# Cross-attention: context split one step ahead, residual normalised out of PSUM, keys' low parts behind eight maxima

## The chip, the core and the metric

The kernel runs on one core of a Trainium2 chip. The metric is the time on the device in microseconds (us), median of several runs; lower is better.

## The reference, cut to what matters

One decoder block: a delta-rule attention layer, a cross-attention layer and a feed-forward layer, each followed by residual and layernorm. Only the second is touched. There are 16 batches, 256 rows of x, 256 rows of context, 16 heads of 32.

```python
def _L0_xattn_ref(q, k, v, Wq, bq, Wk, bk, Wv, bv, Wo, bo):
    qh = (q @ Wq + bq).reshape(B, LQ, HEADS, D_K).transpose(0, 2, 1, 3)
    kh = (k @ Wk + bk).reshape(B, LKV, HEADS, D_K).transpose(0, 2, 1, 3)
    vh = (v @ Wv + bv).reshape(B, LKV, HEADS, D_K).transpose(0, 2, 1, 3)
    scores = jnp.einsum('bhqd,bhkd->bhqk', qh, kh) * scale
    attn = jax.nn.softmax(scores, axis=-1)
    out = jnp.einsum('bhqk,bhkd->bhqd', attn, vh)
    concat = out.transpose(0, 2, 1, 3).reshape(B, LQ, D_MODEL)
    return concat @ Wo + bo
...
x = _layernorm(x + _L0_xattn_ref(x, ctx_512, ctx_512, ...), axis=-1)
```

## The kernel before

The three layers run one after the other; in the second, a step handles one batch b, and its tail projects keys, values and queries of batch b + 2 and takes the row maxima of batch b + 1. Every fp32 operand of a projection is split into a high part (ScalarE rounds it to fp32r) and a low part (VectorE or GpSimd subtracts), and TensorE makes three passes. A step begins with 16 heads of scores, which ScalarE exponentiates; GpSimd adds the two chunks of four heads (`both_chunks`), TensorE weighs the values and sums the weights, and VectorE normalises (`normalize`). Then come the projections, with two heads of scores for the maxima between each two of them, and the output projection. One DMA queue, SyncE's, issues everything in program order: the keys' parts of b + 2 (12 transfers), the next x, then the maxima of b + 1, which the next step's first scores need. PSUM banks 4 and 5 hold in turn the keys' projection, the weighted sums of two groups and the output projection.

Of the kernel before, what the change touches and what calls it, by code (L numbers as in the profile page):

```python
# [90 lines left out]
def plus(b, n):  # L91
    return (b[0], b[1] + n)
# [1052 lines left out]
def cross_layer(nc, io):  # L1145
# [9 lines left out]
    with ctx:  # L1155
# [120 lines left out]
        @block.sync  # L1276
        def _(sp):
            def load_weight(i):
                _, source, kt, st = pieces[i]
                sp.dma_start(st.rearrange("p (k n) -> p k n", k=kt), source.rearrange("(k p) n -> p k n", p=P)).then_inc(w_in[i], 16)  # L1280

            def load(b, par):
                after(sp, cx_los, b, back=1)
                sp.dma_start(cx[:, :, :], io["ctxt"][index(b)].rearrange("(k p) t -> p k t", p=P)).then_inc(cx_in[par], 16)

            def load_x(b, par):
                after(sp, x_bo, b, back=2)
                sp.dma_start(xr[par][:, :, :], io["x1"][index(b)].rearrange("(c p) d -> p c d", p=P)).then_inc(xr_in[par], 16)

            def stack(dst, row, src, j):  # L1290
                return dst[row:row + DH, j::GH, :].bitcast(F32), src[j * DH:(j + 1) * DH, :, :].bitcast(F32)

            def stack_keys(b, par):
                after(sp, st_mm, b, back=2)
                stand_alone(sp)
                after(sp, k_los, b)
                for j in range(GH):
                    for row, src in ((HI_K, k_hi), (LO_K, k_lo), (HI_K2, k_hi)):
                        to, frm = stack(kst[par], row, src, j)
                        sp.dma_start(to, frm).then_inc(kst_in[par], 16)  # L1300

            def stack_queries(b, par):
                after(sp, q_los, b)
                for j in range(GH):
                    for row, src in ((HI_K, q_hi), (LO_K, q_hi), (HI_K2, q_lo)):
                        to, frm = stack(qst[par], row, src, j)
                        sp.dma_start(to, frm).then_inc(qst_in[par], 16)

            def stack_maxes(b, par):
                after(sp, m_los, b)  # L1310
                for i, src in enumerate((m_hi, m_lo)):
                    sp.dma_start(qst[par][ROW_MAX + i:ROW_MAX + i + 1, :, :].bitcast(F32), src[:, :].bitcast(F32)).then_inc(max_in[par], 16)

            def store(b, par):
                after(sp, x2_s, b)
                sp.dma_start(io["x2"][index(b)].rearrange("(c p) d -> p c d", p=P), x2[par][:, :, :]).then_inc(x2_out[par], 16)

            for par in range(2):
                sp.sem_inc(x2_out[par], 16)

            load_weight(0)
            load((0, 0), 0)
            load_x((0, 0), 0)
            load_weight(1)
            sp.dma_start(ident[:, :], io["masks"][:, 0, :]).then_inc(small_in, 16)
            sp.dma_start(bk[:, :], io["bk2"]).then_inc(small_in, 16)
            sp.dma_start(bq[:, :], io["bq2"]).then_inc(small_in, 16)
            load_weight(2)
            load((0, 1), 1)
            load_x((0, 1), 1)  # L1330
            load_weight(3)
            load_weight(4)
            sp.dma_start(consts[:, :], io["consts"]).then_inc(late_in, 16)
            sp.dma_start(bv[:, :], io["bv2"]).then_inc(late_in, 16)
            sp.dma_start(bo[:, :], io["bo2"].partition_broadcast(P)).then_inc(late_in, 16)
            sp.dma_start(ones[:, :], io["ones"]).then_inc(late_in, 16)
            stack_keys((0, 0), 0)
            stack_queries((0, 0), 0)
            stack_keys((0, 1), 1)
            stack_maxes((0, 0), 0)  # L1340
            load_x((0, 2), 0)

            def step(b, par, ahead, behind):
                if ahead > 1:
                    load(plus(b, 2), par)
                if ahead:
                    stack_queries(plus(b, 1), 1 - par)
                if behind:
                    store(plus(b, -1), 1 - par)
                if ahead > 1:  # L1350
                    stack_keys(plus(b, 2), par)
                if ahead > 2:
                    load_x(plus(b, 3), 1 - par)
                if ahead:
                    stack_maxes(plus(b, 1), 1 - par)

            far_steps(sp, step)
            store((B // 2 - 1, 1), 1)
            for par in range(2):
                sp.wait_ge(x2_out[par], 16 * (B // 2 + 1))  # L1360

        @block.tensor
        def _(pe):
# [77 lines left out]
            def weigh(b, par, g, newest):  # L1441

                after(pe, exps, b, GH * (g + 1))
                after(pe, vs, b)
                if g >= 2:
                    after(pe, outs, b, g + 1, 1)
                    after(pe, xt_los, newest)
                else:
                    after(pe, y_s, b, 4, 1)
                for c in range(NC):  # L1450
                    for j in range(GH):
                        h = GH * g + j
                        last = pe.matmul(bank[4 + g][j * DH:(j + 1) * DH, 0:L], v[par][:, c, h * DH:(h + 1) * DH],  # L1453
                                         pt[:, h % SLOTS, c * L:(c + 1) * L], start=c == 0, stop=c == NC - 1)
                last.then_inc(av_mm.sem, 1)
# [97 lines left out]
        def _(act):  # L1553
# [71 lines left out]
                values((0, 1), 1, c)  # L1625
            act.wait_ge(w_los, 5)
            max_high((0, 0), True)

            def step(b, par, ahead):
                nb, np_, mb_ = plus(b, 1), 1 - par, plus(b, 2)  # L1630
                for h in range(H2):
                    exponent(b, h)
                    if h == GH and ahead > 1:
                        x_high(mb_)
                    if h == GH + 2 and ahead > 1:
                        context_high(mb_, par)
                    if h == H2 - 1:
                        out_high(b, 0)
                out_high(b, 1)
                out_high(b, 2)  # L1640
                if ahead > 1:
                    high(mb_, par, k_mm, 4, bk, k_hi, k_his, kst_in)
                out_high(b, GROUPS - 1)
                if ahead > 1:
                    for c in range(NC):
                        values(mb_, par, c)
                    high(mb_, par, q_mm, 0, bq, q_hi, q_his, qst_in)
                if ahead:
                    max_high(nb)

            batch_pairs(act, step)

        @block.vector
        def _(dve):
# [46 lines left out]
            def residual(b, par, c):  # L1701
                after(dve, wo_mm, b, c + 1)
                after(dve, x_bo, b, c + 1)
                dve.tensor_tensor(x2[par][:, c, :], bank[4 + c][:, :], x2[par][:, c, :], ALU.add).then_inc(y_s.sem, 1)
                after(dve, y_s, b, 3 * c + 1)
                dve.bn_stats(stats[:, c, :], x2[par][:, c, :]).then_inc(y_s.sem, 1)
                after(dve, y_s, b, 3 * c + 2)
                stand_alone(dve)
                dve.bn_aggr(mv[:, c, :], stats[:, c, :]).then_inc(y_s.sem, 1)  # L1709

            def normed(b, par, c):
                after(dve, rss, b, 2 * c + 2)
                dve.tensor_scalar(x2[par][:, c, :], x2[par][:, c, :], mv[:, c, 0:1], rs[:, c, :], ALU.subtract, ALU.mult)\
                   .then_inc(x2_s.sem, 1)

            def weight_low(i):
# [25 lines left out]
            def step(b, par, ahead):  # L1742
# [10 lines left out]

                some(range(0, 2))
                normalize(b, GROUPS - 1)
                some(range(2, 4))
                if ahead > 1:
                    low(mb_, par, k_his, 4, bk, k_hi, k_lo, k_los, kst_in)
                some(range(4, 12))
                if ahead > 1:  # L1760
                    low(mb_, par, q_his, 0, bq, q_hi, q_lo, q_los, qst_in, lambda: some(range(12, 16)))
                else:
# [11 lines left out]
        def _(pool):  # L1774
# [45 lines left out]
            pool.wait_ge(w_los, 5)  # L1820
            pool.wait_ge(bo_set, 1)
            add_bias((0, 0), 0)

            def step(b, par, ahead):
                both_chunks(b, 0)
                if ahead > 1:
                    context_low(plus(b, 2), par)
                for g in range(1, GROUPS):
                    both_chunks(b, g)
                for g in range(GROUPS):  # L1830
                    out_low(b, g)
                if ahead:
                    add_bias(plus(b, 1), 1 - par)
                row_scales(b, 0)
                row_scales(b, 1)

            batch_pairs(pool, step)


def ffn_layer(nc, io):  # L1840
# [344 lines left out]
```

## Time and profile before

| | before |
|---|---|
| median of 3 runs (lowest, highest) | 1931.73 us (1929.4, 1934.31) |
| profiled execution, its span | 1932.71 us, 1930.8 us |
| busy: PE, DVE, ACT, POOL | 1772.0, 1187.7, 698.8, 618.8 us |
| granted clock of TensorE, 892 to 1326 us | 1.00 |
| PE busy in 954 to 1016 us (62 us) | 58.28 us |
| first scores of two neighbouring steps | 982.31 us, 1019.02 us |
| `both_chunks` L1788 on POOL | x64, mean 2383 ns |
| waits of PE for ACT at L1453, 850 to 1400 us | 14.3 us in 15 |
| waits of PE for DVE at L1420, same stretch | 9.4 us in 28 |
| `normed` L1713 on DVE, same stretch | x30, mean 1557 ns |

PE is the matrix engine (TensorE) and PEld its weight loads, DVE is VectorE, ACT is ScalarE, POOL is GpSimd, SPq is SyncE's DMA queue. An idle time stands with the instruction that follows it and with what ended it.

### The profile page before, as it was taken

What the parts mean: (1) busy time and instruction counts of PE and PEld (TensorE: products, weight loads), DVE (VectorE), ACT (ScalarE), POOL (GpSimd) and SP (SyncE); (2) the same over time, 40 slices, a digit from 0 to 9 for tenths busy, and PEclk for the clock granted to TensorE, in tenths of its full rate; (3) what the DMA queues carried; (4) which work ended last, traced back from release to release, by engine and by line L of the source; (5) the groups of instructions that cost most, each with busy time, mean ns of one, the idle gap of its engine ahead of it and who ended that gap; (6) DMA issues with size and microseconds to landing.
All of it is one profiled execution on the core that took longest, in us unless ns stands there. A gap on an engine that the chain in (4) does not pass through costs nothing. (4 is left out here: it accounts for less than half of the span.)

```text
span 1930.8 us, 39280 instructions
## 1 busy us (share of the span) xinstructions
PE 1772.0 (92%) x13736; PEld 1473.0 (76%) x13736; DVE 1187.7 (62%) x2059; ACT 698.8 (36%) x1450; POOL 618.8 (32%) x616
## 2 busy tenths in 40 slices
PE   3999999999999997689999999999769999999998
PEld 2778888888888875667777777777558989889896
DVE  5576777777777763467887887887734232333323
ACT  6444455544444431434434434434331111111111
POOL 3234444444444431234544544544500000000000
PEclk7899999999999997889999999999879999999999
DMA  4111211111111110735355445444160110101010
GB/s 137 22 32 46 56 51 41 41 42 42 41 42 54 44 41 23 204 86 140 105 128 132 112 122 132 118 116 120 40 214 23 43 44 22 43 22 43 22 44 23
DMA packets 165802, 137.68 MB, mean 71 GB/s; under 512 B 65136, under 2 KB 135792, under 8 KB 165744
## 3 DMA queue, kind: packets, MB, share of 16 engines
q1 hardware_dynamic: 165744, 136.93, 25.5%
q8 instruction: 34, 0.56, 0.1%
q14 instruction: 24, 0.20, 0.0%
HBM read 57.70 MB, written 28.31 MB: 45 GB/s over the span
## 5 line engine op out<-in xcount | busy, mean ns | idle before, releaser
L106 PE MATMUL f_bank<-f_xt_hi,f_w 128*128 128x256 f32 x1024 | 292.4, 286 | 1.8 <-DVE f_xt_lo L2050 1.8
L108 PE MATMUL f_bank<-f_xt_hi,f_w 128*128 128x256 f32 x1024 | 290.4, 284 | 0.0
L107 PE MATMUL f_bank<-f_xt_lo,f_w 128*128 128x256 f32 x1024 | 288.7, 282 | 0.0
L2060 DVE TENSOR_SCALAR f_hq<-f_bank,f_b 128x256 fp8e4<-128x256 f32 x128 | 61.7, 483 | 253.0 <-ACT f_hq L2016 252.3
L2016 ACT ACTIVATE f_hq<-f_bank,f_b 128x256 fp8e4<-128x256 f32 x128 | 60.5, 473 | 402.7 <-PE f_bank L108 402.7
L106 PEld LDWEIGHTS f_bank<-f_xt_hi,f_w 128*128 128x128 f32 x1024 | 193.9, 189 | 3.9 <-issue 2.1
L107 PEld LDWEIGHTS f_bank<-f_xt_lo,f_w 128*128 128x128 f32 x1024 | 194.6, 190 | 0.4
L108 PEld LDWEIGHTS f_bank<-f_xt_hi,f_w 128*128 128x128 f32 x1024 | 192.6, 188 | 0.0
L1681 DVE TENSOR_REDUCE c_mx<-c_bank 128x2 f32<-128x512 f32 x256 | 164.4, 684 | 36.6 <-PE c_bank L1420 36.6
L1595 ACT ACTIVATE c_pt<-c_bank 128x512 f32<-128x512 f32 x256 | 134.3, 642 | 92.3 <-PE c_bank L1437 69.4
L2121 POOL TENSOR_SCALAR f_va<-f_mv 128x1 f32<-128x1 f32 x32 | 7.9, 246 | 484.8 <-DVE f_mv L2076 481.9
L1788 POOL TENSOR_TENSOR c_both<-c_pt 128x1024 f32<-128x1024 f32 x64 | 151.5, 2383 | 4.5 <-ACT c_pt L1595 4.5
L1697 DVE RECIPROCAL c_o<-c_bank 128x256 f32<-128x256 f32 x64 | 112.3, 1754 | 30.7 <-PE c_bank L1460 30.4
L1420 PE MATMUL c_bank<-c_kst,c_qst 96*128 96x256 f32 x512 | 102.5, 314 | 14.5 <-DVE c_mx L1681 10.8
L1980 PE MATMUL f_bank<-f_w,f_hq 128*128 128x512 fp8e4 x512 | 113.1, 379 | 1.4 <-DVE f_w L2101 1.4
L1420 PEld LDWEIGHTS c_bank<-c_kst,c_qst 96*128 96x128 f32 x512 | 75.8, 198 | 44.4 <-DVE c_mx L1681 36.9
L1437 PE MATMUL c_bank<-c_qst,c_kst 98*128 98x256 f32 x512 | 92.8, 308 | 10.7 <-ACT c_pt L1595 6.5
L1437 PEld LDWEIGHTS c_bank<-c_qst,c_kst 98*128 98x128 f32 x512 | 70.6, 193 | 38.4 <-ACT c_pt L1595 25.7
L1980 PEld LDWEIGHTS f_bank<-f_w,f_hq 128*128 128x128 fp8e4 x512 | 49.9, 98 | 58.5 <-issue 1.6
L630 ACT ACTIVATE d_tap<-d_xt,d_taps 128x256 f32<-128x256 f32 x192 | 84.5, 498 | 4.7 <-DVE d_acc L802 4.3
L1806 POOL TENSOR_SCALAR c_va<-c_mv 128x1 f32<-128x1 f32 x32 | 8.0, 251 | 238.1 <-DVE c_mv L1709 238.1
L1453 PE MATMUL c_bank<-c_pt,c_v 128*32 128x256 f32 x1024 | 69.2, 388 | 15.4 <-ACT c_pt L1595 15.4
(226 smaller groups left out, 4583.6 us busy)
## 6 DMA issues: line engine op xcount, KB each, us to landing
c_kst<-c_k_hi SPq DMA_DIRECT2D x128, 128.0 KB, 2.4
c_qst<-c_q_hi SPq DMA_DIRECT2D x128, 128.0 KB, 2.5
d_xt<-in_xt SPq DMA_DIRECT2D x16, 518.0 KB, 4.7
d_xn<-in_x SPq DMA_DIRECT2D x16, 512.0 KB, 3.6
x_scratch<-d_xn SPq DMA_DIRECT2D x16, 512.0 KB, 2.8
c_xr<-x_scratch SPq DMA_DIRECT2D x16, 512.0 KB, 3.7
c_kst<-c_k_lo SPq DMA_DIRECT2D x64, 128.0 KB, 2.3
c_qst<-c_q_lo SPq DMA_DIRECT2D x64, 128.0 KB, 2.4
```

Of the source, the lines that this page charges most:

```text
L106: pe.matmul(out, lhi, rhi, start=first, stop=False)
L107: pe.matmul(out, lhi, rlo, start=False, stop=False)
L108: return pe.matmul(out, llo, rhi, start=False, stop=last)
L630: last = act.activation(out, xt[par][:, k, t:t + L], ACT.Copy, scale=taps[:, k, t:t + 1])
L1420: last = pe.matmul(bank[2 + h % 2][:, c * L:(c + 1) * L], qst[par][0:STACK, h, c * P:(c + 1) * P], kst[par][0:STACK, h, :], start=True, st ...
L1437: last = pe.matmul(bank[h % GH][:, c * L:(c + 1) * L], kst[par][0:FULL, h, c * P:(c + 1) * P], qst[par][0:FULL, h, :], start=True, stop=True)
L1453: last = pe.matmul(bank[4 + g][j * DH:(j + 1) * DH, 0:L], v[par][:, c, h * DH:(h + 1) * DH], pt[:, h % SLOTS, c * L:(c + 1) * L], start=c ...
L1595: act.activation(pt[:, h % SLOTS, :], bank[h % GH][:, :], ACT.Exp, scale=SCALE).then_inc(exps.sem, 1)
L1681: dve.tensor_reduce(mx[:, :, h:h + 1].rearrange("p c o -> p (c o)"), bank[2 + h % 2][:, :].rearrange("p (c n) -> p c n", c=NC), AX.X, ALU. ...
L1697: dve.reciprocal(o[:, g, :], bk_[:, L:2 * L]).then_inc(recs.sem, 1)
L1788: pool.tensor_tensor(both[g % 2][:, :, :], chunks[:, :, 0:L], chunks[:, :, L:2 * L], ALU.add).then_inc(boths.sem, 1)
L1980: last = pe.matmul(bank[4 + c][:, :], hq[:, par, m, c * P:(c + 1) * P], w2[:, m, :], start=m == 0, stop=m == MT - 1)
```

## The change

The context of batch b + 3 is split at the end of step b, where that of b + 2 was split in the middle of the exponentials of step b. The residual sum is written back to its PSUM bank, its statistics and the normalisation read it there, and `weigh` waits for the normalisation of the bank. The low parts of the keys come after maxima 0 to 7, where they came after 0 to 3.

```diff
@@ sync @@
             stack_maxes((0, 0), 0)
+            load((0, 2), 0)
             load_x((0, 2), 0)
             def step(b, par, ahead, behind):
-                if ahead > 1:
-                    load(plus(b, 2), par)
+                if ahead > 2:
+                    load(plus(b, 3), 1 - par)
@@ tensor, weigh @@
-                    after(pe, y_s, b, 4, 1)
+                    after(pe, x2_s, b, g + 1, 1)
@@ scalar @@
             max_high((0, 0), True)
+            context_high((0, 2), 0)
...
-                    if h == GH + 2 and ahead > 1:
-                        context_high(mb_, par)
...
                     for c in range(NC):
                         values(mb_, par, c)
+                    if ahead > 2:
+                        context_high(plus(b, 3), 1 - par)
                     high(mb_, par, q_mm, 0, bq, q_hi, q_his, qst_in)
@@ vector @@
-                dve.tensor_tensor(x2[par][:, c, :], bank[4 + c][:, :], x2[par][:, c, :], ALU.add).then_inc(y_s.sem, 1)
+                dve.tensor_tensor(bank[4 + c][:, :], bank[4 + c][:, :], x2[par][:, c, :], ALU.add).then_inc(y_s.sem, 1)
-                dve.bn_stats(stats[:, c, :], x2[par][:, c, :]).then_inc(y_s.sem, 1)
+                dve.bn_stats(stats[:, c, :], bank[4 + c][:, :]).then_inc(y_s.sem, 1)
-                dve.tensor_scalar(x2[par][:, c, :], x2[par][:, c, :], mv[:, c, 0:1], rs[:, c, :], ALU.subtract, ALU.mult)\
+                dve.tensor_scalar(x2[par][:, c, :], bank[4 + c][:, :], mv[:, c, 0:1], rs[:, c, :], ALU.subtract, ALU.mult)\
...
-                some(range(2, 4))
+                some(range(2, 8))
                 if ahead > 1:
                     low(mb_, par, k_his, 4, bk, k_hi, k_lo, k_los, kst_in)
-                some(range(4, 12))
+                some(range(8, 12))
@@ gpsimd @@
             add_bias((0, 0), 0)
-            def step(b, par, ahead):
-                both_chunks(b, 0)
-                if ahead > 1:
-                    context_low(plus(b, 2), par)
-                for g in range(1, GROUPS):
+            context_low((0, 2), 0)
+            def step(b, par, ahead, behind):
+                for g in range(GROUPS):
                     both_chunks(b, g)
                 for g in range(GROUPS):
                     out_low(b, g)
                 if ahead:
                     add_bias(plus(b, 1), 1 - par)
+                if ahead > 2:
+                    context_low(plus(b, 3), 1 - par)
                 row_scales(b, 0)
                 row_scales(b, 1)
```

ScalarE and GpSimd now run their steps through `far_steps`, which peels two steps before and four behind the loop, in place of `batch_pairs`.

## Rows read from the trace of the kernel before

**Rows 1.** Timeline of a step's softmax: start, length, engine, line, operation, idle before.

```profile
987.19 0.72 ACT L1561 ACTIVATE c_cx_hi<-c_cx 128x512 fp32r<-128x512 f32 x1
987.98 1.28 POOL L1780 TENSOR_TENSOR c_cx_lo<-c_cx,c_cx_hi 128x512 fp32r<-128x512 f32 x1
...
991.71 2.06 ACT L1595 ACTIVATE c_pt<-c_bank 128x512 f32<-128x512 f32 x4 [1.35 <-POOL c_both L1788]
...
994.01 1.07 PE L1453 MATMUL c_bank<-c_pt,c_v 128*32 128x256 f32 x16 [1.06 <-ACT c_pt L1595]
```

**Rows 2.** Timeline of the same step's projections, VectorE and TensorE's weight loads.

```profile
1002.30 1.65 DVE L1673 SCALAR_TENSOR_TENSOR c_k_lo<-c_bank,c_bk,c_k_hi 128x256 fp32r<-128x256 f32 x4
...
1004.60 0.30 PEld L1420 LDWEIGHTS c_bank<-c_kst,c_qst 96*128 96x128 f32 x2 [0.71 <-DVE c_mx L1681]
```

**Rows 3.** Timeline of SyncE's queue in the same step.

```profile
1012.00 0.39 SPq L1288 DMA_DIRECT2D c_xr<-x_scratch  x1
1016.07 0.56 SPq L1312 DMA_DIRECT2D c_qst<-c_m_hi  x1
```

More of the change, by code:

```diff
@@ L1649, in step @@
                     max_high(nb)
-            batch_pairs(act, step)
+            far_steps(act, step)
         @block.vector
@@ L1822, in _, with step @@
             add_bias((0, 0), 0)
-            def step(b, par, ahead):
-                both_chunks(b, 0)
-                if ahead > 1:
-                    context_low(plus(b, 2), par)
-                for g in range(1, GROUPS):
+            context_low((0, 2), 0)
+            def step(b, par, ahead, behind):
+                for g in range(GROUPS):
                     both_chunks(b, g)
@@ L1833, in step @@
                     add_bias(plus(b, 1), 1 - par)
+                if ahead > 2:
+                    context_low(plus(b, 3), 1 - par)
                 row_scales(b, 0)
                 row_scales(b, 1)
-            batch_pairs(pool, step)
+            far_steps(pool, step)
 def ffn_layer(nc, io):
```

## The prediction, made before the changed kernel was run

> The change acts in the 14 full steps of cross-attention, one per 36.7 us, and in their stage TensorE never rests for long: what it loses, it loses in two places.
>
> The first is the softmax. ScalarE splits the context between two exponentials for 0.72 us, and GpSimd then spends 1.28 us on its low part between two of its 2.4 us sums. The exponentials wait 1.35 us for GpSimd, and TensorE then waits 1.06 us for them, with some 0.4 us more before the scores [rows 1]. Both pieces move to the projections, where ScalarE idles for 2 to 4 us at a time. That gives back about 1.2 us a step.
>
> The second is VectorE. The keys' low parts take 1.65 us in front of maxima for which TensorE's weight loads then wait 0.71 us [rows 2], and once more for 0.30 us. Behind eight maxima they fall in a stretch where VectorE itself waits for TensorE. The first such wait, behind the fourth normalisation, stays. I take 0.8 us a step.
>
> Against this: the keys' copies start about 3.5 us later with respect to the maxima. Their queue is free after 1012.4 us and the maxima go out at 1016.07 us [rows 3], so 3.7 us of slack are used up, and on the next step's first scores some 0.3 us may come back as a wait.
>
> Normalising out of PSUM lengthens the first of two such instructions a little and takes the second away from its collision with GpSimd's sum; VectorE has time there, and the banks are free before the weighted sums want them. I count nothing.
>
> Sum: 1.2 + 0.8 - 0.3 = 1.7 us a step, times 14 = 24 us, a little less for the steps at the ends: 1909 us.
>
> The strongest way to the other side: the keys' twelve transfers hold up the maxima on the one queue by over 3 us instead of 0.3, which costs more than the 2 us gained, 14 us in all, and ends at 1945 us.
>
> I expect 1909 us, with 1899 to 1922 as the range; faster 0.90, within 0.3% 0.06, slower 0.04.

## The result and the profile after

| | before | after |
|---|---|---|
| median of 4 runs (lowest, highest) | 1932.07 us (1929.4, 1934.31) | 1946.41 us (1944.8, 1950.25) |
| profiled execution, its span | 1932.71 us, 1930.8 us | 1950.25 us, 1948.5 us |
| busy: PE, DVE, ACT, POOL | 1772.0, 1187.7, 698.8, 618.8 us | 1780.7, 1168.9, 698.1, 618.0 us |
| VectorE's normalisation of a row block, 850 to 1400 us, mean | 1557 ns | 795 ns |

The ratio is 1.0078, with a 95% interval of 1.0058 to 1.0097: the changed kernel is slower by 14 us, where 23 us less were forecast. The profiled execution is the slowest of its four, 4 us above the median.

A step of cross-attention can be cut at five points of TensorE's timeline. It begins here where TensorE transposes the row maxima of the next batch; then come the first scores, the weighing of the values of the last four heads (`weigh`), the first scores from which maxima are taken, and the first projection of queries. The piece from the first scores to the last `weigh` is called the softmax below. Worked out from the two timelines, mean of the twelve steps whose maxima's transposes lie between 904.75 and 1307.17 us before, and between 906.91 and 1320.66 us after:

| piece of a step, us | before | after |
|---|---|---|
| maxima's transpose to first scores | 4.40 | 6.18 |
| first scores to last `weigh` (the softmax) | 11.61 | 10.70 |
| last `weigh` to first scores for maxima | 1.43 | 1.43 |
| these to the first projection of queries | 10.06 | 9.78 |
| first projection of queries to the maxima's transpose | 9.07 | 9.63 |
| step | 36.57 | 37.73 |

The softmax did become shorter, by 0.91 us, but the piece in front of it grew by 1.78 us. The waits of TensorE between 850 and 1400 us of the changed kernel say for what (engine, tile and line waited from, what for, us in total, times, longest):

```profile
PE c_bank L1438 <- DMA c_qst<-c_m_lo: 21.2, 13, 2.9
PE c_bank L1421 <- DVE c_mx L1683: 15.0, 21, 1.9
PE c_bank L1454 <- ACT c_pt L1596: 2.6, 7, 0.4
```

The wait for ScalarE at the weighing of values, 14.3 us before, is down to 2.6; a wait of 21.2 us for the DMA of the maxima's low part is new. The timeline of the changed kernel around one such wait (start, length, engine, line, operation, idle before), which answers to [rows 3]:

```profile
985.47 0.61 SPq L1300 DMA_DIRECT2D c_kst<-c_k_hi  x1
...
985.96 0.41 DVE L1691 SCALAR_TENSOR_TENSOR c_m_lo<-c_bank,c_m_hi 16x256 fp32r<-16x256 f32 x1 [0.18 <-ACT c_m_hi L1588]
986.33 0.38 SPq L1288 DMA_DIRECT2D c_xr<-x_scratch  x1
986.77 0.56 SPq L1312 DMA_DIRECT2D c_qst<-c_m_hi  x1
...
987.38 0.58 SPq L1312 DMA_DIRECT2D c_qst<-c_m_lo  x1
...
991.03 1.21 PE L1438 MATMUL c_bank<-c_qst,c_kst 98*128 98x256 f32 x8 [1.33 <-DMA c_qst<-c_m_lo]
```

The maxima are ready at 986.37 us and are issued at 986.77, so the queue itself delays them by only 0.4 us. But x of batch b + 3 was issued 0.44 us ahead of them, where before it was 4.07 us [rows 3]. What that does shows in the DMA view of 868 to 1328 us: operation, count, KB each, median us from issue to landing; before:

```profile
c_xr<-x_scratch SPq DMA_DIRECT2D x12, 512.0 KB, 3.6
...
c_qst<-c_m_hi SPq DMA_DIRECT2D x13, 16.0 KB, 2.1
c_qst<-c_m_lo SPq DMA_DIRECT2D x13, 16.0 KB, 2.1
```

and after:

```profile
c_xr<-x_scratch SPq DMA_DIRECT2D x13, 512.0 KB, 4.3
...
c_qst<-c_m_hi SPq DMA_DIRECT2D x13, 16.0 KB, 3.5
c_qst<-c_m_lo SPq DMA_DIRECT2D x13, 16.0 KB, 3.7
```

16 KB land 1.4 to 1.6 us later. The timeline of the changed kernel where the other two parts act, in the order of [rows 1] and [rows 2]:

```profile
999.34 2.06 ACT L1596 ACTIVATE c_pt<-c_bank 128x512 f32<-128x512 f32 x4 [0.68 <-POOL c_both L1790]
...
1001.65 1.07 PE L1454 MATMUL c_bank<-c_pt,c_v 128*32 128x256 f32 x16 [0.37 <-ACT c_pt L1596]
...
1010.02 0.30 PEld L1421 LDWEIGHTS c_bank<-c_kst,c_qst 96*128 96x128 f32 x2 [1.14 <-DVE c_mx L1683]
...
1013.05 0.62 ACT L1562 ACTIVATE c_cx_hi<-c_cx 128x512 fp32r<-128x512 f32 x1
1013.75 1.29 POOL L1782 TENSOR_TENSOR c_cx_lo<-c_cx,c_cx_hi 128x512 fp32r<-128x512 f32 x1 [0.64 <-ACT c_cx_hi L1562]
1014.01 1.65 DVE L1675 SCALAR_TENSOR_TENSOR c_k_lo<-c_bank,c_bk,c_k_hi 128x256 fp32r<-128x256 f32 x4
...
1016.31 0.30 PEld L1421 LDWEIGHTS c_bank<-c_kst,c_qst 96*128 96x128 f32 x2 [0.16 <-DVE c_mx L1683]
```

The exponentials wait 0.68 us for GpSimd in place of 1.35, and TensorE 0.37 us in place of 1.06. The wait for maxima 2 and 3, which the forecast took to stay as it was, has grown to 1.14 us, since TensorE now arrives sooner and VectorE hardly does. In the kernel before it was 0.58 us: ```profile
1001.84 0.30 PEld L1420 LDWEIGHTS c_bank<-c_kst,c_qst 96*128 96x128 f32 x2 [0.58 <-DVE c_mx L1681]
```

The keys' low parts stand in front of the ninth maximum (number 8, counted from 0) and make TensorE wait again, during the queries.

## The experiments

Each kernel was timed in turns with the kernel before. The pieces are cut as in the table above, mean of the same twelve steps.

### The keys' low parts back behind four maxima

```diff
-                some(range(2, 8))
+                some(range(2, 4))
                 if ahead > 1:
                     low(mb_, par, k_his, 4, bk, k_hi, k_lo, k_los, kst_in)
-                some(range(8, 12))
+                some(range(4, 12))
```

> The changed kernel with one part undone: the keys' low parts again behind four maxima. Theory (the queue): in the changed kernel's trace the keys' last copy is issued at 985.47 us, the next x (512 KB) at 986.33, and the maxima right behind at 986.77, and they take 3.5 us to land where they took 2.1; TensorE then waits up to 2.9 us for them. With the low parts back, the copies are issued some 4 us before the maxima are ready, the landing falls back to 2.1 us and the wait to under 0.2 us. From the maxima's transpose to the first scores: 4.4 us, as before, against 6.0. The softmax keeps its 1.1 us, less of the step stays because VectorE's chain of normalisations begins only 0.4 us sooner: a step of 36.0 to 36.2 us, a time of 1923 to 1927 us. Rival (the split of the context at the end of the step, or the residual held in PSUM, costs the time): the time stays at 1940 us or above.

Measured: 1923.92 us, ratio 0.9946 (0.9929 to 0.9962), within the expected range. The pieces are 4.40, 10.32, 1.43, 10.67 and 9.06 us, a step 35.90. The maxima in its DMA view, same stretch, and its waits of TensorE between 850 and 1400 us:

```profile
c_qst<-c_m_lo SPq DMA_DIRECT2D x13, 16.0 KB, 2.1
```

```profile
PE c_bank L1421 <- DVE c_mx L1683: 19.0, 35, 2.2
...
PE c_bank L1454 <- ACT c_pt L1596: 3.0, 8, 0.4
```

The wait for the DMA is gone, and with it the loss. The two other parts of the change are worth 10 us. Of the 1.29 us that the softmax wins, 0.61 come back between the first maxima and the queries (10.06 to 10.67 us), as a wait for VectorE: 19.0 us in 35 times, against 9.4 us in 28 before.

### The keys' low parts moved alone

The kernel before, with `some(range(2, 8))` and `some(range(8, 12))` around the low parts, and nothing else of the change.

> The kernel before with one part of the change alone: the keys' low parts behind eight maxima. Theory (the queue): from the maxima's transpose to the first scores 5.9 us or more against 4.4, landing of the maxima 3.5 us, the query projections 9.6 us against 9.07 because VectorE's 1.65 us stand in front of the ninth maximum, and 0.9 us won between the first pair of maxima and the query projections; the softmax stays at 11.6 us. A step of 37.8 us, a time of 1946 to 1956 us: the whole loss and more with this part alone. Rival (the other two parts cost the time): 1925 to 1935 us.

Measured: 1953.11 us, ratio 1.0105 (1.0084 to 1.0127); the pieces are 6.13, 11.80, 1.43, 9.17 and 9.63 us, a step 38.16. Its waits of TensorE, 850 to 1400 us:

```profile
PE c_bank L1437 <- DMA c_qst<-c_m_lo: 20.6, 14, 1.9
PE c_bank L1453 <- ACT c_pt L1595: 12.8, 14, 1.1
```

This part alone makes the loss: 0.89 us won before the queries, 0.56 us lost in them, 1.73 us lost in front of the scores and 0.19 us in the softmax.

### x behind the maxima

```diff
-                if ahead > 2:
-                    load_x(plus(b, 3), 1 - par)
                 if ahead:
                     stack_maxes(plus(b, 1), 1 - par)
+                if ahead > 2:
+                    load_x(plus(b, 3), 1 - par)
```

> The changed kernel with two neighbours on SyncE's queue exchanged: the load of x of batch b + 3 (512 KB) behind the maxima's two transfers instead of ahead of them. If it is the 512 KB just ahead that hold the maxima up, their landing falls from 3.5 us to some 2.1 to 2.5 us, their issue comes 0.4 us sooner, and the wait of TensorE for them falls from 1.6 us a step to under 0.5: a time of 1921 to 1929 us. If it is the twelve copies of the keys, still under way, the landing stays above 3 us and the time above 1938 us. If the wait isn't the cause at all, 1946 us.

Measured: 1937.01 us, ratio 1.0016 (1.0005 to 1.0027), between the two forecasts. The piece in front of the scores is back at 4.41 us and the maxima land in 2.1 us, right behind the keys' twelve copies. But the softmax takes 11.76 us. Its waits, 850 to 1400 us:

```profile
PE c_bank L1375 <- DMA c_xr<-x_scratch: 15.9, 13, 1.9
PE c_bank L1421 <- DVE c_mx L1683: 15.4, 21, 2.2
```

Line 1375 is the transposes of x, which follow the first four heads' scores. So the 512 KB are what held the maxima up, not the copies of the keys; and behind the maxima they are late themselves.

### The maxima on a queue of their own

```diff
@@ sync, step @@
-                if ahead:
-                    stack_maxes(plus(b, 1), 1 - par)
@@ scalar @@
+            def stack_maxes(b, par):
+                after(act, m_los, b)
+                for i, src in enumerate((m_hi, m_lo)):
+                    act.dma_start(qst[par][ROW_MAX + i:ROW_MAX + i + 1, :, :].bitcast(F32), src[:, :].bitcast(F32)).then_inc(max_in[par], 16)
...
                 if ahead:
                     max_high(nb)
+                    stack_maxes(nb, np_)
```

The diff is cut: the function's old place under SyncE and its one call ahead of the steps move in the same way.

> The changed kernel with the two transfers of the maxima issued by ScalarE on its own queue right after its high part of them, everything else on SyncE's queue as it was. If the order on the one queue is what delays the maxima, they land in about 2.1 us and TensorE's wait for them goes: 1921 to 1930 us. If it is the 16 DMA engines that are busy with the copies, whichever queue they come from, the landing stays at 3 us or more (the queue of SyncE now runs on to the context and the queries' copies without a stop) and the time stays at 1940 us or above.

Measured: 1959.99 us, ratio 1.0131 (1.0113 to 1.0149), slower than the changed kernel by 14 us, with 6.73 us in front of the scores. Timeline of its two queues at one boundary:

```profile
986.38 0.39 SPq L1288 DMA_DIRECT2D c_xr<-x_scratch  x1
986.43 0.53 ACTq L1585 DMA_DIRECT2D c_qst<-c_m_hi  x1
987.00 0.61 ACTq L1585 DMA_DIRECT2D c_qst<-c_m_lo  x1
987.51 0.38 SPq L1284 DMA_DIRECT2D c_cx<-in_ctxt  x1
988.03 1.26 SPq L1307 DMA_DIRECT2D c_qst<-c_q_hi  x2
...
991.43 1.21 PE L1430 MATMUL c_bank<-c_qst,c_kst 98*128 98x256 f32 x8 [1.70 <-DMA c_qst<-c_m_lo]
```

and the maxima in its DMA view, 868 to 1328 us:

```profile
c_qst<-c_m_lo ACTq DMA_DIRECT2D x12, 16.0 KB, 4.8
c_qst<-c_m_hi ACTq DMA_DIRECT2D x11, 16.0 KB, 4.1
```

Issued beside x and not behind it, the same 16 KB take longer still, 4.1 to 4.8 us. SyncE's queue, which no longer stops for the maxima, also sends the context and the queries' copies sooner (the context 1.1 us behind x, where it was 2.4); how much of the added time is theirs was not separated.

### x ahead of the keys' copies

```diff
+                if ahead > 2:
+                    load_x(plus(b, 3), 1 - par)
                 if ahead > 1:
                     stack_keys(plus(b, 2), par)
-                if ahead > 2:
-                    load_x(plus(b, 3), 1 - par)
```

> The changed kernel with the load of x of batch b + 3 issued ahead of the keys' twelve copies instead of behind them; the low parts of the keys stay behind eight maxima. SyncE's queue sits idle until the low parts are done, so the 512 KB go out some 2.5 us before the copies and are gone long before the maxima. If the x right ahead of the maxima is the cause, the maxima land in 2.1 to 2.5 us, neither they nor x is waited for, and a step is 37.25 us less 1.6 of wait, 35.7 us: 1919 to 1925 us. If the keys' twelve copies hold the maxima up by themselves, the landing stays at 3 us or more and the time at 1935 us or above.

Measured: 1917.32 us, ratio 0.9914 (0.9898 to 0.9931), 2 us below the expected range. The pieces are 4.41, 10.33, 1.43, 9.77 and 9.63 us, a step 35.58. Timeline of SyncE's queue:

```profile
1000.94 0.39 SPq L1288 DMA_DIRECT2D c_xr<-x_scratch  x1
1003.31 0.62 SPq L1300 DMA_DIRECT2D c_kst<-c_k_hi  x1
...
1010.45 0.60 SPq L1300 DMA_DIRECT2D c_kst<-c_k_hi  x1
...
1011.54 0.56 SPq L1312 DMA_DIRECT2D c_qst<-c_m_hi  x1
```

Everything else of the change is in this kernel, the late low parts too. x is now issued 10.6 us ahead of the maxima and 2.4 us ahead of the first copy, on a queue that idles there. The maxima land in 2.1 us right behind the keys' copies, and the change is faster by 0.86%.

### The context split alone

The kernel before with the context split one step ahead, and nothing else of the change.

> The kernel before with one part of the change alone: the context split one step ahead. The prediction counted nothing for the normalisation out of PSUM. If that is right this takes as long as the change without its move of the keys' low parts (1923.9 us): 1922 to 1926 us, the softmax at 10.1 to 10.5 us in a step. If the normalisation out of PSUM carries part of the 10 us won there, by letting VectorE or GpSimd into the next softmax sooner, this takes 1927 to 1932 us.

Measured: 1923.32 us, ratio 0.9949 (0.9932 to 0.9965); the pieces are 4.40, 10.39, 1.43, 10.61 and 9.06 us, a step 35.89. That is the time of the kernel that had the normalisation out of PSUM as well (1923.92 us).

### The profile page after: what moved, and what is told of

Same layout as the page of the kernel before. It is cut to its first block and busy times, and to the rows that moved or that the text cites. A ratio compares the mean times of both kernels' runs of the same rounds, so it can differ in the third digit from the quotient of the medians.

```text
span 1948.5 us, 39143 instructions
## 1 busy us (share of the span) xinstructions
PE 1780.7 (91%) x13736; PEld 1481.8 (76%) x13736; DVE 1168.9 (60%) x2059; ACT 698.1 (36%) x1450; POOL 618.0 (32%) x616
## 5 line engine op out<-in xcount | busy, mean ns | idle before, releaser
L1683 DVE TENSOR_REDUCE c_mx<-c_bank 128x2 f32<-128x512 f32 x256 | 165.0, 686 | 30.4 <-PE c_bank L1421 30.4
L1596 ACT ACTIVATE c_pt<-c_bank 128x512 f32<-128x512 f32 x256 | 132.1, 636 | 103.1 <-PE c_bank L1438 93.3
L1790 POOL TENSOR_TENSOR c_both<-c_pt 128x1024 f32<-128x1024 f32 x64 | 151.5, 2382 | 33.4 <-ACT c_pt L1596 32.7
L1421 PE MATMUL c_bank<-c_kst,c_qst 96*128 96x256 f32 x512 | 102.8, 314 | 19.4 <-DVE c_mx L1683 16.1
L1421 PEld LDWEIGHTS c_bank<-c_kst,c_qst 96*128 96x128 f32 x512 | 76.9, 198 | 46.7 <-DVE c_mx L1683 38.1
L802 DVE TENSOR_TENSOR d_acc<-d_acc,d_tap 128x512 f32<-128x512 f32 x96 | 75.3, 785 | 7.3 <-ACT d_tap L630 6.2
L1454 PE MATMUL c_bank<-c_pt,c_v 128*32 128x256 f32 x1024 | 70.2, 393 | 4.1 <-ACT c_pt L1596 3.2
```

The source lines that it names most:

```text
L802: dve.tensor_tensor(acc[:, ks, :], acc[:, ks, :], tap[n % 2][:, :, :], ALU.add).then_inc(conv.sem, 1)
L1421: last = pe.matmul(bank[2 + h % 2][:, c * L:(c + 1) * L], qst[par][0:STACK, h, c * P:(c + 1) * P], kst[par][0:STACK, h, :], start=True, st ...
L1596: act.activation(pt[:, h % SLOTS, :], bank[h % GH][:, :], ACT.Exp, scale=SCALE).then_inc(exps.sem, 1)
L1683: dve.tensor_reduce(mx[:, :, h:h + 1].rearrange("p c o -> p (c o)"), bank[2 + h % 2][:, :].rearrange("p (c n) -> p c n", c=NC), AX.X, ALU. ...
L1790: pool.tensor_tensor(both[g % 2][:, :, :], chunks[:, :, 0:L], chunks[:, :, L:2 * L], ALU.add).then_inc(boths.sem, 1)
```

## Why the prediction was wrong

**The main cause.** The change moved the keys' low parts later, and so the keys' twelve copies and what stands behind them on the one DMA queue. The load of the next x, 512 KB, was now issued 0.44 us ahead of the maxima where it had been 4.07 us ahead. The maxima's 16 KB landed in 3.5 to 3.7 us where they had taken 2.1, and TensorE waited for them at the start of a step, 21.2 us in 13 times between 850 and 1400 us. With that one load issued ahead of the keys' copies, and all else of the change kept, the kernel took 1917.3 us against 1946.4 us: the place of this one load cost 29 us, and turned a gain of 15 into a loss of 14. With the low parts put back instead, the maxima again landed in 2.1 us and the kernel took 1923.9 us; the low parts moved alone cost some 20 us (1953.1 us, ratio 1.0105).

**Forecast: the context's split gives 1.2 us a step back.** Right in mechanism, mis-sized in what reaches the end. The softmax (first scores to the last weighing of values) went from 11.61 to 10.39 us with this part alone, a gain of 1.22 us. But 0.55 us of it came back between the first scores for maxima and the queries (10.06 to 10.61 us), where TensorE waits for VectorE's maxima: 17.8 us in 35 times between 850 and 1400 us, against 9.4 us in 28. VectorE's chain of normalisations, which these maxima follow, starts only 0.5 us sooner (the first reciprocal 7.65 us after the first scores in the mean of twelve steps, against 8.17). Net 0.68 us a step, and 9 us in all: 1923.3 against 1932.6 us.

**Forecast: the keys' low parts behind eight maxima give 0.8 us.** 0.89 us were won before the queries, measured with this part alone. The forecast took VectorE to be idle behind the eighth maximum. It is, but for less than the 1.65 us of the low parts, as the timeline of the kernel before shows (start, length, idle before in brackets):

```profile
1007.43 1.29 DVE L1681 TENSOR_REDUCE c_mx<-c_bank 128x2 f32<-128x512 f32 x2 [0.99 <-PE c_bank L1420]
1009.35 1.29 DVE L1681 TENSOR_REDUCE c_mx<-c_bank 128x2 f32<-128x512 f32 x2 [0.63 <-PE c_bank L1420]
```

The piece from the first projection of queries to the maxima's transpose went from 9.07 to 9.63 us. The net was 0.33 us and not 0.8.

**Forecast: 0.3 us come back because the maxima start late.** This is the step that failed. The queue's time was counted in issues alone. By that count twelve copies and a load end 0.4 us after the maxima are ready, which is what the trace shows (986.37 to 986.77 us). What the load moves was not counted. Its 512 KB take 4.3 us to land, so they were still under way when the maxima were issued 0.44 us behind them, and the piece in front of the first scores grew by 1.78 us, six times the 0.3. Another 0.37 us are in the softmax: 10.70 us in the changed kernel, 10.33 us with the load out of the way. Most of it goes with TensorE's clock, which fell at some of the waits: of the twelve steps, three were granted 0.84 to 0.86 of full speed in the softmax, which took 11.51 us in their mean, and nine were granted 1.00 and took 10.44 us. That is an estimate of 0.27 of the 0.37 us. The windows view of the changed kernel (stretch, length, busy us and count of PE, PEld, DVE, ACT and POOL, granted clock, DMA share, GB/s):

```profile
868.00:874.00 6.00, 5.39 (x25) 3.96 (x23) 4.04 (x9) 0.38 (x1) 0.79 (x2) 1.00 0.85 219
874.00:880.00 6.00, 4.82 (x32) 4.37 (x36) 3.17 (x7) 3.84 (x8) 2.92 (x3) 0.72 0.91 221
```

The kernel before was granted 1.00 in both stretches. In the changed kernel the mean of 0.72 mixes the two levels, 2.4 and 1.2 GHz, in the 6 us in which a wait of 1.79 us ended. The lower level also followed the waits of 2.87, 1.70 and 1.84 us; behind the other nine, of 1.28 to 1.57 us, the clock stayed at 1.00. After the rest of 2.87 us the first eight matmuls took 2.07 us, where they take 1.1 us in the kernel before.

**The sum.** Forecast: 1.2 + 0.8 - 0.3 = 1.7 us won a step. Measured, part by part: 0.68 + 0.33 - 2.15, which is 1.14 us lost a step, where 2.15 is the changed kernel's step (37.73 us) less the one with the load moved (35.58 us). The two timelines show 1.16 us, and over 14 steps that is 16 us; the medians differ by 14.

**The way to the other side, as forecast: the twelve copies hold the maxima up on the queue, 1945 us.** The time is almost that (1946.4 us), but that is in part luck: the maxima were indeed what was late, but the twelve copies did not hold them up. With the maxima right behind the twelve copies and x issued ahead of these they landed in 2.1 us. Nor does a queue of their own help: with the maxima issued on ScalarE's queue, 0.05 us after x, they took 4.1 to 4.8 us and the kernel 1960.0 us, though SyncE's queue then also sent the context and the queries' copies sooner. The Trainium skill, DMA: Bandwidth & Descriptors, "Issuing engines are not separate DMA queues", says that transfers run on the same 16 DMA engines and interleave whichever engine started them; this run agrees, in that the other queue gave no shelter (4.1 to 4.8 us against 3.5 to 3.7). How the 16 KB and the 512 KB share these engines, no run here shows.

**Putting x behind the maxima does not heal it.** The maxima then landed in 2.1 us, but TensorE waited 15.9 us in 13 times, at its transposes, for x itself, and the kernel took 1937.0 us. The transposes of x start about 1 us after the first scores (1.05 us in the changed kernel's step at 991 us), so the load has to go out well before either.

**Forecast: nothing from the normalisation out of PSUM.** Right: 1923.3 us without it and 1923.9 us with it, both with the context split ahead. The instruction did become shorter (1557 to 795 ns in the mean), off the path.

## What to carry to other kernels

When a producer is moved later, follow everything that stands behind it on its DMA queue, and count the bytes in flight and not only the slots of issue: a small transfer that a step waits for should have no large one right ahead of it, and a second queue did not cure that here. Send the large one early, in a stretch where the queue idles; here that turned a loss of 14 us into a gain of 15. And count a gain on one engine only up to the next engine in the chain: nearly half of what the softmax won (0.55 of 1.22 us) was waited away at VectorE's maxima.

## What the hardware showed that I had not expected

A 16 KB transfer that lands in 2.1 us behind twelve copies of 128 KB, issued some 0.65 us apart, takes 3.5 to 3.7 us right behind a single one of 512 KB. A queue of its own did not protect it (4.1 to 4.8 us).

The second normalisation of a step runs beside GpSimd's addition of two chunks. With its source in SBUF, in the kernel with the context's split alone, the two normalisations and the addition are (timeline):

```profile
979.50 0.52 DVE L1715 TENSOR_SCALAR c_x<-c_x,c_mv,c_rs 128x512 f32<-128x512 f32 x1
...
980.77 2.37 POOL L1790 TENSOR_TENSOR c_both<-c_pt 128x1024 f32<-128x1024 f32 x1
980.84 2.58 DVE L1715 TENSOR_SCALAR c_x<-c_x,c_mv,c_rs 128x512 f32<-128x512 f32 x1 [0.83 <-POOL c_rs L1811]
```

and with its source in PSUM, in the kernel with x ahead of the keys' copies:

```profile
980.65 0.78 DVE L1715 TENSOR_SCALAR c_x<-c_bank,c_mv,c_rs 128x512 f32<-128x512 f32 x1
...
981.86 2.39 POOL L1790 TENSOR_TENSOR c_both<-c_pt 128x1024 f32<-128x1024 f32 x1
981.93 0.81 DVE L1715 TENSOR_SCALAR c_x<-c_bank,c_mv,c_rs 128x512 f32<-128x512 f32 x1 [0.50 <-POOL c_rs L1811]
```

Out of SBUF it takes 0.52 us alone and 2.58 us beside GpSimd's addition, and ends 0.28 us after it; out of PSUM it takes 0.78 us alone and 0.81 us beside it.
